# Two self attentions of a transformer kernel, each rewritten as one loop over token tiles

## What was changed

Both self attentions become one loop each. Iteration t of PE in block 3: scores of t, output product of t-2, values of t-1, value product of t+1, transposes of the norm of t-3. In block 5: first half of the scores of t, output product of t-2, second half, half of the value product of t+1, values of t-1, the other half, transposes of t-2. The four quarters of the next product stand one by one in the last four iterations. Scores and values have banks 0 to 3, all else takes banks 4 to 7 in turn. ACT and DVE are written in the matching order: `softmax` is cut in two, the norm of earlier tiles stands between its halves (block 3) or before the second one (block 5). The weight split `next_after("2.v")`, and `next_after("4.v")`, moves into iteration 7; the wait for the output weights moves before the loop. In block 3 the scaled tiles go to `A3t` instead of `SCP`, which the loop still uses; POOL's memset of `Z` at the end of that area therefore moves behind the powers of the next norm. `QJ` is stored tile by tile so that the norm of t-2 can overwrite it in `H`.

The diff, without part of the plan, part of ACT's side, and helpers that only got a new parameter:

```diff
-    for t in range(T):
-        J.add(("v3", t), "act", unit="2.v")
-    for t in range(T + 1):
+    dense = itertools.cycle(range(4, 8))
+    J.add(("v3", 0), "act", unit="2.v", at=next(dense))
+    for t in range(T + 3):
         if t < T:
-            J.add(("s3", t), "act", banks=4)
-        if t >= 1:
-            J.add(("o3", t - 1), "dve", banks=4, split=True)
-    turn(lambda t: J.add(("x3", t), "dve", unit="2.o"), "t6", lambda g: features(("h2", 0), "dve", "2.w1.0", g, True))
+            J.add(("s3", t), "act", banks=4, at=0)
+        if t >= T:
+            J.add(("h2", 0, 0, t - T + 1), "dve", unit="2.w1.0", split=True, at=next(dense))
+        if 2 <= t < T + 2:
+            J.add(("x3", t - 2), "dve", unit="2.o", at=next(dense))
+        if 1 <= t < T + 1:
+            J.add(("o3", t - 1), "dve", banks=4, split=True, at=0)
+        if t + 1 < T:
+            J.add(("v3", t + 1), "act", unit="2.v", at=next(dense))
+        elif t == T - 1:
+            J.add(("h2", 0, 0, 0), "dve", unit="2.w1.0", split=True, at=next(dense))
+        if t >= 3:
+            J.add(("t6", t - 3), "dve", split=True, at=next(dense))
...
-        QJ = Hf.rearrange("p (c t) -> p c t", c=C)
+        QJ = Hf.rearrange("p (t c n) -> p c t n", c=C, n=P)
...
-            wait(("v3", T - 1))
-            for t in range(T + 1):
+            token_major(("v3", 0), w, T1, 0)
+            wait(("v3", 0))
+            wo3 = wait_unit("2.o")
+            for t in range(T + 3):
                 if t < T:
                     self_scores("s3", t, [(A0, A1)])
-                if t >= 1:
+                if t >= T:
+                    feature_major(("h2", 0), w1, T1, 0, [t - T + 1])
+                if 2 <= t < T + 2:
+                    wait(("o3", t - 2))
+                    token_major(("x3", t - 2), wo3, T1, t - 2)
+                if 1 <= t < T + 1:
                     pe.wait_ge(prob_ready, prob["s3", t - 1])
+                    wait(("v3", t - 1))
                     self_values("o3", t - 1, A2t, SCP[:, 2 + (t - 1) % 2, :])
-            wo3 = wait_unit("2.o")
-
-            def out3(t):
-                wait(("o3", t))
-                token_major(("x3", t), wo3, T1, t)
-
-            turn(out3, "t6", lambda: feature_major(("h2", 0), wait_unit("2.w1.0"), T1, 0))
+                if t + 1 < T:
+                    token_major(("v3", t + 1), w, T1, t + 1)
+                if t == T - 1:
+                    w1 = wait_unit("2.w1.0")
+                    wait(("t6", TG - 1))
+                    feature_major(("h2", 0), w1, T1, 0, [0])
+                if t >= 3:
+                    transpose_tile("t6", t - 3, xn, XNB["t6"])
+            wait(("t6", T - 1))
             for b in range(4):
                 if b == 0:
...
                     nc.tensor.matmul(banks(("qj", g, m)), jb[:, m, :], A2[:, m, grp(g)], start=True, stop=True).then_inc(ready, 1)
             w = wait_unit("4.v")
-            for t in range(T):
-                token_major(("v5", t), w, T1, t)
-            wait(("v5", T - 1))
+            token_major(("v5", 0), w, T1, 0)
             wait(("qj", G - 1, C - 1))
-            for t in range(T + 1):
+            wo5 = wait_unit("4.o")
+
+            def values_part(t, chunks):
+
+                if chunks[0] == 0:
+                    wait_banks(("v5", t))
+                for c in chunks:
+                    mm = split_product(banks(("v5", t)), cut(T1, slice(None), c, tok(t)), cut(w, slice(None), c, slice(None)),
+                                       c == 0, c == C - 1)
+                if chunks[-1] == C - 1:
+                    mm.then_inc(ready, 1)
+
+            def output(t):
+
+                if 0 <= t < T:
+                    wait(("o5", t))
+                    token_major(("x5", t), wo5, T1, t)
+
+            for t in range(T + 3):
                 if t < T:
-                    self_scores("s5", t, [(A0, A1), (QJ, A3)])
-                if t >= 1:
+                    self_scores("s5", t, [(A0, A1), (QJ, A3)], lambda: output(t - 2))
+                else:
+                    output(t - 2)
+                if t + 1 < T:
+                    values_part(t + 1, range(0, C // 2))
+                if 1 <= t < T + 1:
                     pe.wait_ge(prob_ready, prob["s5", t - 1])
+                    wait(("v5", t - 1))
                     self_values("o5", t - 1, A2t, SCP[:, 2 + (t - 1) % 2, :])
-            wo5 = wait_unit("4.o")
-
-            def out5(t):
-                wait(("o5", t))
-                token_major(("x5", t), wo5, T1, t)
-
-
-            turn(out5, "t8", lambda: feature_major(("sg",), wait_unit("5.gate"), T1, 0), lambda t: H[:, t, :])
+                if t + 1 < T:
+                    values_part(t + 1, range(C // 2, C))
+                if t == T - 1:
+                    w1 = wait_unit("5.gate")
+                    wait(("t8", TG - 1))
+                if t >= T - 1:
+                    feature_major(("sg",), w1, T1, 0, [t - T + 1])
+                if 2 <= t < T + 2:
+                    transpose_tile("t8", t - 2, lambda t: H[:, t, :], XNB["t8"])
+            wait(("t8", T - 1))
             per_token_rows("rrow", T1, "router")
...
-            for t in range(T + 1):
+
+            drain_values(0)
+            for t in range(T + 3):
+                if t == T - 1:
+                    next_after("2.v")
...
-                if t >= 1:
+                if t >= T:
+                    high_relu(0, 0, [t - T + 1])
+                if 1 <= t < T + 1:
                     high_values("o3", t - 1)
...
+                if t + 1 < T:
+                    drain_values(t + 1)
+                elif t == T - 1:
+                    high_relu(0, 0, [0])
+                if t >= 3:
+                    high_scaled("t6", t - 3, T1h, v_("g2"), v_("b2"), None, A3t)
...
+            power("n5")
             nc.gpsimd.memset(Z, 0.0).then_inc(zero_made, 1)
-            power("n5")
...
-            low_values("o3", T - 1)
-            def out3_drain(t):
-                residual(("x3", t), H, None)
-                return "x3", t
-
-            def low_relu(b, g):
-                for m in range(C):
+            def low_relu(b, g, ms=range(C)):
+                for m in ms:
 
                     dve.wait_ge(high, J.hi["h2", b, g, m])
                     nc.vector.scalar_tensor_tensor(B1l[:, m, grp(g)], banks(("h2", b, g, m)), 0.0, B1h[:, m, grp(g)].bitcast(F32),
                                                    ALU.max, ALU.subtract).then_inc(dve_drained, 1)
 
-            turn(out3_drain, "n6", "t6", H, low_scaled("t6", T1), lambda: low_relu(0, 0))
+            def low_norm(t):
+                low(("t6", t), T1, (A_, A_, tok(t)), A3t[:, t, :])
+
+            for t in range(T + 4):
+                if t < T:
+                    dve.wait_ge(act_drained, J.drain["s3", t][1])
+                    softmax_begin(SCP[:, t % 2, :])
+                if 4 <= t < T + 2:
+                    low_norm(t - 4)
+                if 3 <= t < T + 3:
+                    norm("n6", "t6", H, t - 3)
+                if t >= T + 2:
+                    low_norm(t - 4)
+                if t == T - 1:
+                    next_after("2.v")
+                if t < T:
+                    softmax_end("s3", t, SCP[:, t % 2, :], SCP[:, 2 + t % 2, :])
+                if T <= t < T + 3:
+                    low_relu(0, 0, [t - T + 1])
+                if 2 <= t < T + 2:
+                    residual(("x3", t - 2), H, None)
+                    dve.wait_ge(dve_drained, J.drain["x3", t - 2][1])
+                    stats(H, t - 2)
+                    base("n6", t - 2)
+                if 1 <= t < T + 1:
+                    low_values("o3", t - 1)
+                if t == T - 1:
+                    low_relu(0, 0, [0])
             next_after("2.o")
 
...
-            next_after("4.v")
-            for t in range(T):
+
+            def scores_drain(t):
                 dve.wait_ge(ready, J.ready["s5", t])
                 bk = banks(("s5", t), 4)
                 nc.vector.scalar_tensor_tensor(SCP[:, t % 2, :].rearrange("p (l n) -> p l n", l=HG), bk[:, :, 0:P], float(DK) ** -0.5,
                                                bc(con_("causal").unsqueeze(1), P, HG, P), ALU.mult, ALU.add).then_inc(dve_drained, 1)
                 dve.wait_ge(dve_drained, J.drain["s5", t][1])
                 fence()
-                softmax("s5", t, SCP[:, t % 2, :], SCP[:, 2 + t % 2, :])
-                if t >= 1:
+
+            drain_values(0)
+            for t in range(T + 4):
+                if 2 <= t < T + 2:
+                    residual(("x5", t - 2), X, "bo5")
+                    dve.wait_ge(dve_drained, J.drain["x5", t - 2][1])
+                    stats(X, t - 2)
+                    base("n8", t - 2)
+                if t < T:
+                    scores_drain(t)
+                    softmax_begin(SCP[:, t % 2, :])
+                if 2 <= t < T + 2:
+                    norm("n8", "t8", X, t - 2)
+                if 1 <= t < T + 1:
 ```

(16 more changed lines are left out.)

100 lines of the change are left out of this document (52 added, 48 removed).

## The computation

```python
# block 3, L0_ffn: 16 heads of 32
xn = layer_norm(x, g1, b1)
q, k, v = heads(xn @ Wq), heads(xn @ Wk), heads(xn @ Wv)
attn = softmax(q @ k.T / sqrt(32))
x = x + merge(attn @ v) @ Wo
xn2 = layer_norm(x, g2, b2)
gate = xn2 @ Wg                      # then top 2 of 8 experts
h = relu(einsum('td,edh->teh', xn2, W1))

# block 5, L1_attn: as above, causal, with biases, and
scores = q @ k.T / sqrt(32) + lam * ((tanh(q) @ J) @ tanh(k).T)
x = x + merge(softmax(scores) @ v) @ Wo + bo
# block 6, L1_ffn: layer norm, router, shared gate (silu), experts
```

## Where the time went without the edit

| | |
|---|---|
| runs | 1880.67, 1882.12, 1891.25 us; median 1882.12 |
| profiled execution | 1885.22 us, span 1883.4 us |
| TensorE (PE) | busy 1650.8 us, 88% of the span |
| VectorE (DVE) | busy 944.4 us, 50% |
| ScalarE (ACT) | busy 646.0 us, 34% |
| GpSimd (POOL) | busy 143.2 us, 8% |
| mean granted clock of PE | 0.921 |

### Profiler output for the unedited kernel

The page is one execution under the profiler, slowest core; times in us unless marked ns, Lnnn a source line. Parts: engine busy times, 40 slices in busy tenths (PEclk is TensorE's granted clock), DMA queues, the critical chain, the costliest instruction groups (busy, mean ns, idle before and its releaser), DMA issues.

```text
span 1883.4 us, 37877 instructions
## 1 busy us (share of the span) xinstructions
PE 1650.8 (88%) x16852; PEld 1337.6 (71%) x16852; DVE 944.4 (50%) x1370; ACT 646.0 (34%) x1138; POOL 143.2 (8%) x144
## 2 busy tenths in 40 slices
PE   4988789999965899998999999999799649878887
PEld 3734678887754788877888888888677547756665
DVE  5322774336135464563555555555551445566675
ACT  2211153334331412222443333333324112266661
POOL 1300610001000100030000000000030001300003
PEclk9989789999985999999999999999899658988899
DMA  5297001110110011111111111111201000488884
GB/s 200 79 363 294 1 23 51 45 61 35 45 47 4 23 45 45 45 53 50 58 57 53 52 52 52 52 35 35 74 18 54 4 5 1 149 305 309 316 299 151
DMA packets 60128, 171.41 MB, mean 91 GB/s; under 512 B 6432, under 2 KB 23328, under 8 KB 49600
## 3 DMA queue, kind: packets, MB, share of 16 engines
q1 hardware_dynamic: 57408, 160.62, 24.5%
q0 software_dynamic: 2560, 8.39, 1.4%
HBM read 150.57 MB, written 18.35 MB: 90 GB/s over the span
## 4 chain that ended last, share of the span: by engine, by line
PE 74%; DVE 8%; issue 8%; DMA 5%; ACT 3%; POOL 2%; SPq 0%; DVEq 0%; POOLq 0%; ACTq 0%
PE PS L758 20%; PE PS L759 19%; PE PS L760 19%; DMA pool_area<-xs_dram 3%; PE PS L986 2%; PE PS L1123 2%; PE PS L1092 2%; PE PS L865 1%; PE PS L1125 1%; PE PS L886 1%; PE PS L1000 1%; PE PS L1107 1%; DVE bns L1601 1%; PE PS L1187 1%; PE PS L773 1%
## 5 line engine op out<-in xcount | busy, mean ns | idle before, releaser
L758 PE MATMUL PS<-T1h,Wh 128*128 128x512 f32 x512 | 205.5, 401 | 17.0 <-DVE T1l L1679 11.9
L759 PE MATMUL PS<-T1l,Wh 128*128 128x512 f32 x512 | 203.3, 397 | 0.0
L760 PE MATMUL PS<-T1h,Wl 128*128 128x512 f32 x512 | 203.1, 397 | 0.0
L1666 DVE TENSOR_TENSOR Wl<-W,Wh 128x2048 fp32r<-128x2048 f32 x58 | 132.8, 2291 | 126.6 <-ACT Wh L1239 126.6
L1239 ACT CAST Wh<-W 128x2048 fp32r<-128x2048 f32 x58 | 110.6, 1908 | 144.0 <-PE PS L760 132.1
L1539 POOL TENSOR_TENSOR rs<-ve,half 128x1 f32<-128x1 f32 (+1 forms) x64 | 50.2, 784 | 1427.9 <-DVE ve L1616 1096.5
L758 PE MATMUL PS<-CTh,Wh 128*128 128x256 f32 x512 | 148.1, 289 | 0.6 <-ACT SCP L1427 0.6
L759 PE MATMUL PS<-CTl,Wh 128*128 128x256 f32 x512 | 144.6, 282 | 0.0
L760 PE MATMUL PS<-CTh,Wl 128*128 128x256 f32 x512 | 144.5, 282 | 0.0
L2002 DVE COPY pool_area<-PS 128x512 f32<-128x512 f32 x64 | 44.3, 692 | 165.7 <-PE PS L760 165.7
L758 PEld LDWEIGHTS PS<-T1h,Wh 128*128 128x128 f32 x512 | 99.0, 193 | 39.2 <-DVE T1l L1679 13.0
(11 more groups left out here) (316 smaller groups left out, 3408.6 us busy)
## 6 DMA issues: line engine op xcount, KB each, us to landing
W<-units_dram SPq DMA_DIRECT2D x58, 1024.0 KB, 5.2
pool_area<-units_dram SPq DMA_DIRECT2D x23, 1024.0 KB, 5.6
pool_area<-ctx_t_dram SPq DMA_DIRECT2D x32, 512.0 KB, 4.1
T1f<-ctx_dram SPq DMA_DIRECT2D x25, 512.0 KB, 7.0
H<-ctx_t_dram SPq DMA_DIRECT2D x15, 516.0 KB, 7.9
T1f<-ctx_t_dram SPq DMA_DIRECT2D x12, 516.0 KB, 7.6
xs_dram<-pool_area SPq DMA_DIRECT2D x23, 256.0 KB, 2.5
pool_area<-xs_dram SPq DMA_DIRECT2D x23, 256.0 KB, 5.6
```

The costliest lines, as they stand in the source:

```text
L758: nc.tensor.matmul(out_, a[0], b[0], start=first, stop=False)
L759: nc.tensor.matmul(out_, a[0], b[1], start=False, stop=False)
L760: return nc.tensor.matmul(out_, a[1], b[0], start=False, stop=last)
L1666: nc.vector.tensor_tensor(low_w(u), raw(u), high_w(u).bitcast(F32), ALU.subtract).then_inc(w_split, 1)
```

## A guess before measuring

Instruction supply was taken to bound both loops. Stages of 96 (A) and 116 us (B) save 30.6 + 35.2, less 7 for the clock: 59, so 1826 profiled, 1823 median; own range 1813 to 1837, 8 in 10 for 1812 to 1846.

## Timing with the edit

Change in run time: -2.5%.

The changed kernel takes 1838.1 us (median of 4 runs, 1834.0 to 1841.4), the kernel before on the same chip 1886.5: a ratio of 0.975, 95% interval 0.9726 to 0.9773. It is 48 us faster, where 59 were forecast; 1838 lies in the range of 1812 to 1846, and 1 us above the narrower 1813 to 1837 that the prediction calls the forecast's own.

The account below looks back on a forecast made before the run.

Parts of the forecast that it names:

- Bound by instruction supply: Both old attention loops: PE waits for instructions, one 16 KB packet of 128 small-matmul records each 3.73 us.
- A becomes bound by DVE's ring: A, block 3's attention stage: iterations wait for DVE's chain from scores to low values, 9.7 us each; stage 30 us less.
- DVE nearly without idle time: Sign expected in A's iterations of some 10 us, with PE released by DVE's `T1l` at the scores.
- B stays bound by supply at 12.0: B, block 5's attention stage: 412 records per iteration, 3.22 packets, 12.0 us of supply; stage 35 us less.
- Iterations 0 to 3, 30 us: A's first four iterations, outputs and norms still missing: 4.1, 7.8, 9.2 and 9.1 us.
- 85.5 us: B from first to last scores: 21.8 packets x 3.73 = 81.5, plus longer packets with whole products and three waits.
- The clock: Both loops: 0.5 us charged for each of 14 iterations for dense work at 1.2 GHz, 7 us.
- Rival 1: Both loops: the clock sinks for half the loop time, 28 us saved, 1854 us; chance 0.14.
- Some 12.5 us in A: Rival 2: DVE's ring takes 12.5 us rather than 9.7 over 6 iterations, 17 us more, 1840; chance 0.08.
- B's ring of 10.3: Rival 3: supply no limit between dense products, B's iteration 10.3 us instead of 12, 10 us less, 1813; chance 0.07.
- Nothing hidden: Rival 4, both loops: fetch starts only when PE runs dry, dense products hide none; no change, 1882; chance 0.03.
- slower: Rival 5: 1.2 GHz throughout both loops, PE the bound, 22 us slower, 1904; chance 0.04.

Follow-up runs that it names:

- after_again: The changed kernel itself, unedited, run again on another chip as partner for later edits: 1833.1 us, ratio 0.973.
- b_only: The change with only block 5's attention interleaved and block 3 as in the kernel before: 1858.3 us, ratio 0.986.
- before_more: The kernel before, with each of block 3's small score matmuls cut in two, 1024 more records: 1917.8 us.
- tuned_again: Second run of the changed kernel with low halves and weight splits earlier, output-weight wait later, a value product moved in A: 1824.4 us, ratio 0.9693.

## Review

### Why the prediction was right, and where it was off

- *Bound by instruction supply.* Right, and shown: more records lengthened an old loop by 27 us at the same columns, fewer shortened the new one by 15 to 20, and each longer stop named "issue" ends 1.2 to 1.6 us after a packet has landed.
- *A becomes bound by DVE's ring.* Right from iteration 4: 28.8 us for 29.1, released by L1761, and taking 1.7 us out of the ring ended it. Wrong for iterations 0 to 3, which stood still for packets. But "DVE nearly without idle time" was wrong: it is busy 20.68 of 28.80 us. A ring is a chain of waits over three engines, not a busy engine. The 8.5 for PE's own work was 8.7.
- *B stays bound by supply at 12.0.* Right for most iterations (11.9 to 12.4 in four of the seven). Wrong as an average over the loop: 94.1 for 85.5.
- *The terms that failed.* "Iterations 0 to 3, 30 us" and "85.5 us": I counted records and divided by 128, as if dense work anywhere in a packet's time would cover it. What counts is what falls between two borders. In A's start three small runs follow each other with one product between, which gave stops of 1.52 and 1.47 us (iteration 1 took 12.6 us, where the sum has 7.8), and a border one record ahead of iteration 3's value product gave one of 1.69 (12.2 for 9.1); in B there were two stops of 2.1 at the start and one of 2.42. The 22 packets of B's loop came 4.3 us apart, where the sum has 3.73 to 3.9.
- *The clock.* 7 us were charged, and the slow products took some 15 longer, 3 of these in the tails. The mechanism is the one named (dense matmuls at 0.43), but in these loops it sits behind a few stops of 1.4 us and more, not spread at 0.5 per iteration. How much shorter the stages would be without it, no run isolates. Rival 1 (half the loop at 1.2 GHz) did not come: mean clocks are 0.82 to 1.00 in A and 0.87 to 1.00 in B.
- *Added up.* The stages missed 96 + 116 by 18.9; 7 of these were charged as clock, and 4.3 were gained outside, which leaves 7.6 on the profiled time (1826 forecast, 1834.0 measured). Those 4.3 were luck: no term of the sum has them, and the part ahead of A, where 2.8 of them lie, takes 514.6 to 520.0 us in the profiles of all runs. The medians stand 15 apart: this profile was the fastest of its four runs, 4.1 below their median, while the forecast set the median 3.1 below the profiled time. So it is in part luck that 1838 lies in the range: it is outside the forecast's own, and the rest of the range was there for rivals that did not come.
- *Rivals 2 to 5.* Some 12.5 us in A came only where a packet and the clock struck (iterations 1 and 3, 12.6 and 12.2), not from ACT. B's ring of 10.3 came only when records were taken out. Nothing hidden, and slower, are excluded by the 0.975.
- *What was to show it.* The clock (0.82 and more) came as said, and so did iterations 4 to 6 of A and most of B's. The stages, 104.6 for 95 to 102 and 126.3 for 115 to 123, missed above; in `after_again` B's 120.4 was inside. And one sign of being wrong half came: PE's longest wait in A is the 3.09 for the split, but by total "issue" is still the largest in its loop (4.7), all of it in iterations 0 to 3.

### What to carry to other kernels

Where a loop of tiny matmuls shows "issue" in front of PE, count records between the stops: if it is the same number each time, and a packet of instructions lands shortly before each stop ends, the loop waits for its instructions. Dense work put in between is then free as far as it fits into a packet's time (3.6 to 3.9 us here, for 128 records). Don't average: lay the dense pieces so that each packet's worth of records has some, and look for the border that falls between small work and a product, since a stop there can be paid twice, once as idle time and once at half clock (2.4 and 2.2 us in B's fifth iteration). Where waits of 1 to 4 us are concerned, judge an edit by its stage in the trace.

### What was not expected of the hardware

The stops fall at the same records in each run of the same code, and 48 records ahead of a loop moved a 15 us iteration by two places. The interval between packets differs a little between executions: from start to start, 3.71 us on average in the windows of the earlier trace rows, 3.62 and 3.59 in A's old loop in `b_only` and `before_more`. And the part behind the second row products, the same code in all, took 282.2 to 293.8 us in the profiles, which is more than most of these edits are worth. Matmuls that compute nothing can pay: 24 of them shortened the first two iterations of B by 4.6 us, and B as a whole by 1.8 against `tuned_again`.
